# A mask-and-multiply kernel on one core: masks made in place, seven chunks an instruction, and TensorE looping over single chunks

## Chip, cores and metric

The kernel runs on 1 core of one Trainium2 chip. The metric is the device time of one execution in microseconds (us). Engines are named as in the profile: PE is TensorE (PEld its weight loads, PEldq and PEq its sequencer), DVE is VectorE, POOL is GpSimd and SP is SyncE.

## What is computed

`x` is a 1024 x 12500 matrix of int32 zeros and ones, `W` a 12500 x 16 matrix of float32:

```python
m = (x0 > 0).astype(W.dtype)          # 1024 x 12500
s = m @ W                             # 1024 x 16
q = m @ jnp.sum(W * W, axis=-1)       # 1024
return 0.5 * (jnp.sum(s * s, axis=-1) - q)
```

## The kernel before

The 12500 fields lie on the 128 partitions in 97 whole chunks (a chunk is 128 fields by 1024 batch columns of `x`, transposed on the host), and the 84 fields that are left are packed into two partial chunks of 64 and 32 rows. `W` is stored as three bf16 parts whose sum stands for the float32 value, and each part has a 17th column with the matching part of -0.5 times the row's sum of squares; so the moving operand of every product is 3 x 17 = 51 columns of `wq_parts`. The mask of a chunk is the stationary operand: a chunk is eight tiles of 128 batch columns, tile `j` is loaded as PE weights (LDWEIGHTS) and one MATMUL adds to PSUM bank `j` of `acc`. The banks are never emptied before the end.

**Stages.** SP loads `w` and then `x_plain` as int32 in two loads (the two partial chunks with 8 chunks, then 4 chunks). From then on POOL loads with a cast from int32 to bf16: four loads of 14 chunks into the two buffers `x_half` in turn (L139), a block of 8 chunks (L129), and then the last 21 chunks (the tail) split by batch column: `x_trunk` holds seven of the eight tiles in loads of 8, 6, 4, 2 and 1 chunks (L147), `x_last` the eighth tile in loads of 10, 6, 3 and 2 (L153). A load into a buffer in use waits until DVE has made all masks of the 14 chunks before it, because the masks lie elsewhere.

**DVE** prepares `wq_parts` in 11 steps (L166 to L185), makes `mask_left`, and then makes one mask for each two chunks (L188) into `masks`, a ring of two slots; before each it waits until PE has used the slot (`mask_used`).

**PE** runs the two partial chunks, then 19 turns of a hardware loop (L288) of two slots of two chunks, 32 LDWEIGHTS and 32 MATMULs a turn, and for the trunk five turns of a second loop (L304) with 28 of each. All go through one helper, so all are L269. Mask addresses are constants in both loops, since the slots are; the address of a chunk's weights depends on the turn:

```python
pe.wait_ge(mask_ready, turn * RING + (s + 1))          # L290
for c in range(PAIR):
    weights = weights_of(turn * (RING * PAIR) + (s * PAIR + c))
    for j in range(TILES):
        a = c * BATCH + j * P
        last = product(j, masks[:, s, a:a + P], weights)
```

The 21 products of the eighth tile are written out one by one, with constant addresses. When the trunk's last product is done DVE adds the parts of seven banks (L239), halves the squares (L249), and only then makes the masks of `x_last`; PE multiplies these, DVE closes the eighth tile (L239, L262), and SP stores 4 KB.

Of the kernel before, what the change touches and what calls it, by code (L numbers as in the profile page):

```python
# [7 lines left out]
ALU = mybir.AluOpType  # L8
# [27 lines left out]
PLAIN_LOADS = [8, 4]  # L36
# [3 lines left out]
BLOCKS = [(0, 0, 8)]  # L40

PAIR = 2
RING = 2
PLAIN_PAIRS = PLAIN // PAIR
HALF_PAIRS = HALF // PAIR
PAIRS = MAIN // PAIR


TRUNK_LOADS = [8, 6, 4, 2, 1]
TRUNK_PAIRS = TAIL // PAIR  # L50
# [3 lines left out]
def build(nc: bass.Bass, x: bass.AP, W: bass.AP, out: bass.AP):  # L54

    FACTORS = W.shape[2]
    COLS = FACTORS + 1
    assert MAIN == PLAIN + 2 * TURNS * HALF + sum(k for _, _, k in BLOCKS) and PAIRS % RING == 0
    assert TRUNK_PAIRS % RING == 0 and sum(TRUNK_LOADS) == sum(LAST_LOADS) == TRUNK_PAIRS * PAIR + 1 == TAIL

    with ExitStack() as ctx:  # L61
# [7 lines left out]
        x_half = [sb(f"x_half{h}", [P, HALF * BATCH], BF16) for h in range(2)]  # L69
        masks = sb("masks", [P, RING, PAIR * BATCH], BF16)  # L70
        x_trunk = sb("x_trunk", [P, TAIL * TRUNK], BF16)
        x_last = sb("x_last", [P, TAIL * P], BF16)
        mask_last = sb("mask_last", [P, TAIL * P], BF16)
        mask_left = sb("mask_left", [P, LEFT], BF16)
        w = sb("w", [P, ALL_CHUNKS, FACTORS], F32)
        w_rest = sb("w_rest", [P, ALL_CHUNKS, FACTORS], F32)
        w_sq = sb("w_sq", [P, ALL_CHUNKS, FACTORS], F32)
        q = sb("q", [P, ALL_CHUNKS], F32)
        q_half = sb("q_half", [P, ALL_CHUNKS], F32)
        q_rest = sb("q_rest", [P, ALL_CHUNKS], F32)  # L80
# [10 lines left out]
        block_loaded = [sem(f"block_loaded{n}") for n in range(len(BLOCKS))]  # L91
# [3 lines left out]
        left_ready = sem("left_ready")  # L95
        mask_ready = sem("mask_ready")

        mask_used = sem("mask_used")
# [5 lines left out]
        PREP_STEPS = 11  # L104
        CLOSE_STEPS = 5

        def block_start(n):
            return PLAIN + 2 * TURNS * HALF + sum(k for _, _, k in BLOCKS[:n])

# [15 lines left out]
        def _(pool):  # L125
            def load_block(n):
                h, c, k = BLOCKS[n]
                at = LEFT + block_start(n) * BATCH
                pool.dma_start(x_half[h][:, c * BATCH:(c + k) * BATCH],  # L129
                             x[:, at:at + k * BATCH]).then_inc(block_loaded[n], 16)  # L130


            pool.wait_ge(plain_loaded[0], 16)
            for b in range(2 * TURNS):
                if b >= 2:

                    pool.wait_ge(mask_ready, PLAIN_PAIRS + (b - 1) * HALF_PAIRS)
                at = LEFT + (PLAIN + b * HALF) * BATCH
                pool.dma_start(x_half[b % 2][:, :], x[:, at:at + HALF * BATCH]).then_inc(half_loaded[b % 2], 16)  # L139


            pool.wait_ge(mask_ready, PLAIN_PAIRS + (2 * TURNS - 1) * HALF_PAIRS)
            load_block(0)
# [13 lines left out]
        def _(dve):  # L157

            def w_part(t):
                return wq_parts[:, :, t, 0:FACTORS]  # L160

            def q_part(t):
                return wq_parts[:, :, t, FACTORS]

            dve.wait_ge(w_loaded, 16)
            nc.vector.tensor_copy(w_part(0), w[:, :, :]).then_inc(prep_done, 1)  # L166
            nc.vector.tensor_tensor(w_sq[:, :, :], w[:, :, :], w[:, :, :], ALU.mult).then_inc(prep_done, 1)  # L167
            dve.wait_ge(prep_done, 1)
            nc.vector.tensor_tensor(w_rest[:, :, :], w[:, :, :], w_part(0), ALU.subtract).then_inc(prep_done, 1)  # L169
            dve.wait_ge(prep_done, 3)  # L170
            nc.vector.tensor_copy(w_part(1), w_rest[:, :, :]).then_inc(prep_done, 1)  # L171
            dve.wait_ge(prep_done, 4)
            nc.vector.tensor_tensor(w_part(2), w_rest[:, :, :], w_part(1), ALU.subtract).then_inc(prep_done, 1)  # L173

            nc.vector.tensor_reduce(q[:, :], w_sq[:, :, :], AX_X, ALU.add).then_inc(prep_done, 1)  # L175
            dve.wait_ge(prep_done, 6)
            nc.vector.tensor_scalar(q_half[:, :], q[:, :], -0.5, None, ALU.mult).then_inc(prep_done, 1)
            dve.wait_ge(prep_done, 7)
            nc.vector.tensor_copy(q_part(0), q_half[:, :]).then_inc(prep_done, 1)
            dve.wait_ge(prep_done, 8)  # L180
            nc.vector.tensor_tensor(q_rest[:, :], q_half[:, :], q_part(0), ALU.subtract).then_inc(prep_done, 1)
            dve.wait_ge(prep_done, 9)
            nc.vector.tensor_copy(q_part(1), q_rest[:, :]).then_inc(prep_done, 1)
            dve.wait_ge(prep_done, 10)
            nc.vector.tensor_tensor(q_part(2), q_rest[:, :], q_part(1), ALU.subtract).then_inc(prep_done, 1)  # L185
# [4 lines left out]
            def pair_mask(slot, h, c):  # L190
                src = x_half[h][:, c * BATCH:(c + PAIR) * BATCH]
                make_mask(masks[:, slot, :], src).then_inc(mask_ready, 1)

            dve.wait_ge(plain_loaded[0], 16)
            make_mask(mask_left[:, :], x_plain[:, 0:LEFT]).then_inc(left_ready, 1)

            k = 0
            for n, count in enumerate(PLAIN_LOADS):
                dve.wait_ge(plain_loaded[n], 16)
                for _ in range(count // PAIR):  # L200
                    a = LEFT + k * PAIR * BATCH
                    dve.wait_ge(mask_used, k + 1)
                    make_mask(masks[:, k % RING, :], x_plain[:, a:a + PAIR * BATCH]).then_inc(mask_ready, 1)
                    k += 1

            with dve.Fori(0, TURNS, 1) as turn:
                for h in range(2):
                    dve.wait_ge(half_loaded[h], (turn + 1) * 16)
                    for n in range(HALF_PAIRS):
                        k = h * HALF_PAIRS + n  # L210

                        dve.wait_ge(mask_used, turn * (2 * HALF_PAIRS) + (PLAIN_PAIRS + k + 1))  # L212
                        pair_mask((PLAIN_PAIRS + k) % RING, h, n * PAIR)

            for b, (h, c, count) in enumerate(BLOCKS):
                dve.wait_ge(block_loaded[b], 16)
                for n in range(count // PAIR):
                    k = block_start(b) // PAIR + n
                    dve.wait_ge(mask_used, k + 1)
                    pair_mask(k % RING, h, c + n * PAIR)  # L220

            c = 0
            for n, count in enumerate(TRUNK_LOADS):
                dve.wait_ge(trunk_loaded[n], 16)
                while count:
# [133 lines left out]
```

## Time and profile before

| what | value |
|---|---|
| median of 3 runs | 129.26 us (129.11 to 129.28) |
| the profiled execution's own time | 129.02 us |
| its span, first to last instruction | 127.1 us |
| mean granted TensorE clock | 0.718 |
| read from HBM | 52.06 MB, 410 GB/s over the span |
| PE, PEld, DVE busy | 38.2, 32.9, 50.7 us |

The span is what the rows below are timed in, in us from its start; 1.9 us of the execution lie outside it. Busy times are sums over an engine's instructions and say nothing on what they waited for. Register, branch and semaphore instructions do not count as busy; the view of a source line lists them, under the name of the engine's sequencer.

### The profile page before, as it was taken

To read this page: it belongs to the slowest core of one execution; us is meant where nothing else is said; L and a number is where in the kernel's file an instruction comes from. 1 tells how busy PE (TensorE), PEld (TensorE's weight loads), DVE (VectorE), ACT (ScalarE), POOL (GpSimd) and SP (SyncE) were. 2 spreads that over 40 slices of the span, in tenths; PEclk is the share of its full clock that TensorE was granted. 3 is DMA by queue.
4 is the path that set the end of the run, shared out by engine and by line. 5 is a ranking of instruction groups with operands and counts; after the bars stand their busy time and mean duration, and the time that the engine had idled before them with its cause. 6 is when DMAs were issued, how large, how long until landed. Compare 5 with 4: busy or idle time off the path is not lost.

```text
span 127.1 us, 1939 instructions
## 1 busy us (share of the span) xinstructions
PE 38.2 (30%) x792; PEld 32.9 (26%) x792; DVE 50.7 (40%) x71; POOL 7.8 (6%) x18
## 2 busy tenths in 40 slices
PE   0000015740008600058100284000970810815552
PEld 0000014630008500057100273000850800705441
DVE  0399979910017500068000482001751601532572
POOL 0000040000000100000100006900000000000000
PEclk9999999999999965557755559555586555555555
DMA  4999799797979797979797979697899999999980
GB/s 110 507 395 496 341 438 334 171 262 171 280 153 280 153 280 153 280 153 280 153 280 153 280 153 289 144 280 148 191 248 204 217 217 191 217 213 205 209 150 1
DMA packets 2594, 29.81 MB, mean 235 GB/s; under 512 B 416, under 2 KB 928, under 8 KB 1440
## 3 DMA queue, kind: packets, MB, share of 16 engines
q0 software_dynamic: 2016, 22.28, 82.9%
q1 hardware_dynamic: 576, 7.50, 14.3%
q8 instruction: 1, 0.02, 0.0%
q14 instruction: 1, 0.01, 0.0%
HBM read 52.06 MB, written 0.00 MB: 410 GB/s over the span
## 4 chain that ended last, share of the span: by engine, by line
DMA 82%; DVE 6%; PE 6%; issue 2%; POOL 2%; SPq 0%; DVEq 0%
DMA x_half<-x_dram 39%; DMA x_trunk<-x_dram 32%; DMA x_plain<-x_dram 11%; PE acc L269 6%; DVE masks L188 5%; POOL x_trunk L147 1%; DVE sums L239 1%; POOL x_half L129 0%; DVE mask_last L188 0%; SPq L114 0%; DVE sums L249 0%; DVE halves L262 0%; DVEq L212 0%; DVEq L61 0%
## 5 line engine op out<-in xcount | busy, mean ns | idle before, releaser
L269 PE MATMUL acc<-wq_parts,masks 128*128 x755 | 36.1, 213 | 66.6 <-DVE masks L188 65.9
L269 PEld LDWEIGHTS acc<-wq_parts,masks 128*128 128x128 bf16 x755 | 31.4, 114 | 71.3 <-issue 70.9
L188 DVE TENSOR_SCALAR masks<-x_half 128x2048 bf16<-128x2048 bf16 x32 | 21.7, 693 | 53.4 <-DMA x_half<-x_dram 49.2
L188 DVE TENSOR_SCALAR masks<-x_trunk 128x1792 bf16<-128x1792 bf16 (+1 forms) x11 | 6.4, 604 | 13.8 <-DMA x_trunk<-x_dram 12.9
L188 DVE TENSOR_SCALAR masks<-x_plain 128x2048 bf16<-128x2048 int32 x6 | 7.0, 1224 | 0.6 <-PE acc L269 0.6
L269 PE MATMUL acc<-wq_parts,mask_left 64*128 64x51 bf16 (+1 forms) x16 | 0.6, 216 | 18.4 <-DVE mask_left L188 18.4
L139 POOL DMA_DIRECT2D x_half<-x_dram x4 | 2.4, 593 | 58.1 <-DVE masks L188 42.5
L269 PEld LDWEIGHTS acc<-wq_parts,mask_left 64*128 64x128 bf16 (+1 forms) x16 | 0.4, 109 | 18.5 <-DVE wq_parts L185 18.4
L166 DVE CAST wq_parts<-w 128x1584 bf16<-128x1584 f32 x1 | 1.8, 1803 | 5.2 <-DMA w<-W_dram 5.2
L147 POOL DMA_DIRECT2D x_trunk<-x_dram x5 | 2.7, 557 | 0.0
L153 POOL DMA_DIRECT2D x_last<-x_dram x4 | 2.2, 602 | 0.0
L269 PE MATMUL acc<-wq_parts,mask_last 128*128 128x51 bf16 x21 | 1.6, 223 | 1.4 <-DVE mask_last L188 1.3
L173 DVE TENSOR_TENSOR wq_parts<-w_rest,wq_parts 128x1584 bf16<-128x1584 f32 x1 | 1.8, 1809 | 0.0
L171 DVE CAST wq_parts<-w_rest 128x1584 bf16<-128x1584 f32 x1 | 1.8, 1805 | 0.0
L169 DVE TENSOR_TENSOR w_rest<-w,wq_parts 128x1584 f32<-128x1584 f32 x1 | 1.8, 1803 | 0.0
L167 DVE TENSOR_TENSOR w_sq<-w 128x1584 f32<-128x1584 f32 x1 | 1.8, 1798 | 0.0
L175 DVE TENSOR_REDUCE q<-w_sq 128x99 f32<-128x1584 f32 x1 | 1.8, 1796 | 0.0
L269 PEld LDWEIGHTS acc<-wq_parts,mask_last 128*128 128x128 bf16 x21 | 1.1, 117 | 1.9 <-DVE mask_last L188 1.6
L129 POOL DMA_DIRECT2D x_half<-x_dram x1 | 0.5, 527 | 16.5 <-DVE masks L188 16.5
L188 DVE TENSOR_SCALAR mask_last<-x_last 128x1280 bf16<-128x1280 bf16 (+3 forms) x4 | 1.3, 333 | 0.3
L239 DVE TENSOR_REDUCE sums<-acc 128x119 f32<-128x357 f32 (+1 forms) x2 | 0.7, 370 | 0.9 <-PE acc L269 0.9
L188 DVE TENSOR_SCALAR mask_left<-x_plain 128x768 bf16<-128x768 int32 x1 | 0.7, 718 | 0.0
(13 smaller groups left out, 3.2 us busy)
## 6 DMA issues: line engine op xcount, KB each, us to landing
x_half<-x_dram POOLq DMA_DIRECT2D x4, 3584.0 KB, 27.8
x_plain<-x_dram SPq DMA_DIRECT2D x1, 4480.0 KB, 14.6
x_plain<-x_dram SPq DMA_DIRECT2D x1, 2048.0 KB, 21.0
x_half<-x_dram POOLq DMA_DIRECT2D x1, 2048.0 KB, 20.5
x_trunk<-x_dram POOLq DMA_DIRECT2D x1, 1792.0 KB, 29.5
x_trunk<-x_dram POOLq DMA_DIRECT2D x1, 1344.0 KB, 34.8
x_trunk<-x_dram POOLq DMA_DIRECT2D x1, 896.0 KB, 38.6
w<-W_dram SPq DMA_DIRECT2D x1, 792.0 KB, 4.4
```

Source lines behind the costliest of these rows:

```text
L139: pool.dma_start(x_half[b % 2][:, :], x[:, at:at + HALF * BATCH]).then_inc(half_loaded[b % 2], 16)
L147: pool.dma_start(x_trunk[:, c * TRUNK:(c + k) * TRUNK], x[:, at:at + k * TRUNK]).then_inc(trunk_loaded[n], 16)
L153: pool.dma_start(x_last[:, c * P:(c + k) * P], x[:, at:at + k * P]).then_inc(last_loaded[n], 16)
L166: nc.vector.tensor_copy(w_part(0), w[:, :, :]).then_inc(prep_done, 1)
L167: nc.vector.tensor_tensor(w_sq[:, :, :], w[:, :, :], w[:, :, :], ALU.mult).then_inc(prep_done, 1)
L169: nc.vector.tensor_tensor(w_rest[:, :, :], w[:, :, :], w_part(0), ALU.subtract).then_inc(prep_done, 1)
L171: nc.vector.tensor_copy(w_part(1), w_rest[:, :, :]).then_inc(prep_done, 1)
L173: nc.vector.tensor_tensor(w_part(2), w_rest[:, :, :], w_part(1), ALU.subtract).then_inc(prep_done, 1)
L175: nc.vector.tensor_reduce(q[:, :], w_sq[:, :, :], AX_X, ALU.add).then_inc(prep_done, 1)
L188: return nc.vector.tensor_scalar(dst, src, 0.0, None, ALU.is_gt)
L239: return nc.vector.tensor_reduce(sums[:, j:j + k, :], acc[:, j:j + k, 0:PARTS * COLS].rearrange("p j (t f) -> p j f t", t=PARTS), AX_X, AL ...
L269: return nc.tensor.matmul(acc[:, j, 0:PARTS * COLS], mask, weights, start=start, stop=stop, skip_group_check=True)
```

## The change

Four things change. Masks overwrite the data they are made from (`x_ring`, `x_trunk`, `x_last`), seven chunks by one instruction, and DVE waits for PE nowhere; the plain chunks are 4 + 4 with a mask buffer of their own, and the block becomes `REST`, 12 chunks. A load into the ring waits for PE's `chunk_used` where it waited for DVE's masks. PE has one loop turn for one chunk in every loop, waits once a chunk, addresses the masks through the loop variable, and runs 19 of the 21 products of the eighth tile in a loop of one product a turn. `W` gets its 17th column in float32, so that three parts are split off all 17 columns at once: 6 steps on DVE for 11.

```diff
-PLAIN_LOADS = [8, 4]
+PLAIN_LOADS = [4, 4]
 PLAIN = sum(PLAIN_LOADS)
...
-BLOCKS = [(0, 0, 8)]
-PAIR = 2
-RING = 2
-PLAIN_PAIRS = PLAIN // PAIR
-HALF_PAIRS = HALF // PAIR
-PAIRS = MAIN // PAIR
+ROUND = 2 * HALF
+REST = MAIN - PLAIN - TURNS * ROUND
...
         x_plain = sb("x_plain", [P, LEFT + PLAIN * BATCH], I32)
-        x_half = [sb(f"x_half{h}", [P, HALF * BATCH], BF16) for h in range(2)]
-        masks = sb("masks", [P, RING, PAIR * BATCH], BF16)
+        mask_plain = sb("mask_plain", [P, PLAIN * BATCH], BF16)
+        mask_left = sb("mask_left", [P, LEFT], BF16)
+        x_ring = sb("x_ring", [P, ROUND * BATCH], BF16)
...
-        mask_left = sb("mask_left", [P, LEFT], BF16)
...
-            def load_block(n):
-                h, c, k = BLOCKS[n]
-                at = LEFT + block_start(n) * BATCH
-                pool.dma_start(x_half[h][:, c * BATCH:(c + k) * BATCH],
-                             x[:, at:at + k * BATCH]).then_inc(block_loaded[n], 16)
...
             pool.wait_ge(plain_loaded[0], 16)
             for b in range(2 * TURNS):
                 if b >= 2:
 
-                    pool.wait_ge(mask_ready, PLAIN_PAIRS + (b - 1) * HALF_PAIRS)
-                at = LEFT + (PLAIN + b * HALF) * BATCH
-                pool.dma_start(x_half[b % 2][:, :], x[:, at:at + HALF * BATCH]).then_inc(half_loaded[b % 2], 16)
...
-            pool.wait_ge(mask_ready, PLAIN_PAIRS + (2 * TURNS - 1) * HALF_PAIRS)
-            load_block(0)
+                    pool.wait_ge(chunk_used, PLAIN + (b - 1) * HALF)
+                at, h = LEFT + (PLAIN + b * HALF) * BATCH, b % 2 * HALF * BATCH
+                pool.dma_start(x_ring[:, h:h + HALF * BATCH],
+                               x[:, at:at + HALF * BATCH]).then_inc(half_loaded[b % 2], 16)
+            pool.wait_ge(chunk_used, PLAIN + (2 * TURNS - 1) * HALF)
+            at = LEFT + (MAIN - REST) * BATCH
+            pool.dma_start(x_ring[:, 0:REST * BATCH], x[:, at:at + REST * BATCH]).then_inc(rest_loaded, 16)
...
-            def w_part(t):
-                return wq_parts[:, :, t, 0:FACTORS]
-            def q_part(t):
-                return wq_parts[:, :, t, FACTORS]
             dve.wait_ge(w_loaded, 16)
-            nc.vector.tensor_copy(w_part(0), w[:, :, :]).then_inc(prep_done, 1)
-            nc.vector.tensor_tensor(w_sq[:, :, :], w[:, :, :], w[:, :, :], ALU.mult).then_inc(prep_done, 1)
+            plain_w = w[:, :, 0:FACTORS]
+            nc.vector.scalar_tensor_tensor(out=w_sq[:, :, :], in0=plain_w, scalar=-0.5, in1=plain_w, op0=ALU.mult,
+                                           op1=ALU.mult).then_inc(prep_done, 1)
             dve.wait_ge(prep_done, 1)
-            nc.vector.tensor_tensor(w_rest[:, :, :], w[:, :, :], w_part(0), ALU.subtract).then_inc(prep_done, 1)
+            nc.vector.tensor_reduce(w[:, :, FACTORS], w_sq[:, :, :], AX_X, ALU.add).then_inc(prep_done, 1)
+            dve.wait_ge(prep_done, 2)
+            nc.vector.tensor_copy(wq_parts[:, :, 0, :], w[:, :, :]).then_inc(prep_done, 1)
             dve.wait_ge(prep_done, 3)
-            nc.vector.tensor_copy(w_part(1), w_rest[:, :, :]).then_inc(prep_done, 1)
+            nc.vector.tensor_tensor(w_rest[:, :, :], w[:, :, :], wq_parts[:, :, 0, :],
+                                    ALU.subtract).then_inc(prep_done, 1)
             dve.wait_ge(prep_done, 4)
-            nc.vector.tensor_tensor(w_part(2), w_rest[:, :, :], w_part(1), ALU.subtract).then_inc(prep_done, 1)
-            nc.vector.tensor_reduce(q[:, :], w_sq[:, :, :], AX_X, ALU.add).then_inc(prep_done, 1)
-            dve.wait_ge(prep_done, 6)
...
-            nc.vector.tensor_copy(q_part(1), q_rest[:, :]).then_inc(prep_done, 1)
-            dve.wait_ge(prep_done, 10)
-            nc.vector.tensor_tensor(q_part(2), q_rest[:, :], q_part(1), ALU.subtract).then_inc(prep_done, 1)
+            nc.vector.tensor_copy(wq_parts[:, :, 1, :], w_rest[:, :, :]).then_inc(prep_done, 1)
+            dve.wait_ge(prep_done, 5)
+            nc.vector.tensor_tensor(wq_parts[:, :, 2, :], w_rest[:, :, :], wq_parts[:, :, 1, :],
+                                    ALU.subtract).then_inc(prep_done, 1)
...
-            def pair_mask(slot, h, c):
-                src = x_half[h][:, c * BATCH:(c + PAIR) * BATCH]
-                make_mask(masks[:, slot, :], src).then_inc(mask_ready, 1)
             dve.wait_ge(plain_loaded[0], 16)
...
-            k = 0
-            for n, count in enumerate(PLAIN_LOADS):
+            c = 0
+            for n, k in enumerate(PLAIN_LOADS):
                 dve.wait_ge(plain_loaded[n], 16)
-                for _ in range(count // PAIR):
-                    a = LEFT + k * PAIR * BATCH
-                    dve.wait_ge(mask_used, k + 1)
-                    make_mask(masks[:, k % RING, :], x_plain[:, a:a + PAIR * BATCH]).then_inc(mask_ready, 1)
-                    k += 1
+                make_mask(mask_plain[:, c * BATCH:(c + k) * BATCH],
+                          x_plain[:, LEFT + c * BATCH:LEFT + (c + k) * BATCH]).then_inc(mask_ready, k)
+                c += k
+            def ring_mask(c, k):
+                part = x_ring[:, c * BATCH:(c + k) * BATCH]
+                make_mask(part, part).then_inc(mask_ready, k)
 
             with dve.Fori(0, TURNS, 1) as turn:
                 for h in range(2):
                     dve.wait_ge(half_loaded[h], (turn + 1) * 16)
-                    for n in range(HALF_PAIRS):
-                        k = h * HALF_PAIRS + n
-                        dve.wait_ge(mask_used, turn * (2 * HALF_PAIRS) + (PLAIN_PAIRS + k + 1))
-                        pair_mask((PLAIN_PAIRS + k) % RING, h, n * PAIR)
-            for b, (h, c, count) in enumerate(BLOCKS):
-                dve.wait_ge(block_loaded[b], 16)
-                for n in range(count // PAIR):
-                    k = block_start(b) // PAIR + n
-                    dve.wait_ge(mask_used, k + 1)
-                    pair_mask(k % RING, h, c + n * PAIR)
+                    ring_mask(h * HALF, HALF // 2)
+                    ring_mask(h * HALF + HALF // 2, HALF // 2)
+            dve.wait_ge(rest_loaded, 16)
+            ring_mask(0, REST // 2)
+            ring_mask(REST // 2, REST - REST // 2)
 
             c = 0
             for n, count in enumerate(TRUNK_LOADS):
                 dve.wait_ge(trunk_loaded[n], 16)
-                while count:
-                    k = min(PAIR, count)
-                    dve.wait_ge(mask_used, PAIRS + c // PAIR + 1)
-                    make_mask(masks[:, c // PAIR % RING, 0:k * TRUNK],
-                              x_trunk[:, c * TRUNK:(c + k) * TRUNK]).then_inc(mask_ready, 1)
+                for k in ([count // 2] * 2 if count > 2 else [count]):
+                    part = x_trunk[:, c * TRUNK:(c + k) * TRUNK]
+                    make_mask(part, part).then_inc(mask_ready, k)
                     c += k
-                    count -= k
 
             def last_mask(n):
                 c, k = sum(LAST_LOADS[:n]), LAST_LOADS[n]
                 dve.wait_ge(last_loaded[n], 16)
-                make_mask(mask_last[:, c * P:(c + k) * P], x_last[:, c * P:(c + k) * P]).then_inc(last_ready, 1)
+                make_mask(x_last[:, c * P:(c + k) * P], x_last[:, c * P:(c + k) * P]).then_inc(last_ready, k)
 
...
+            def chunk_products(chunk, masks, place, tiles, stop=False):
+                pe.wait_ge(mask_ready, chunk + 1)
+                weights = weights_of(chunk)
+                for j in range(tiles):
+                    last = product(j, masks[:, bass.ds(place * (tiles * P) + j * P, P)], weights, stop=stop)
+                return last
...
-                last.then_inc(mask_used, 1)
                 at += share
 
-            with pe.Fori(0, PAIRS // RING, 1) as turn:
-                for s in range(RING):
-                    pe.wait_ge(mask_ready, turn * RING + (s + 1))
-                    for c in range(PAIR):
-                        weights = weights_of(turn * (RING * PAIR) + (s * PAIR + c))
-                        for j in range(TILES):
-                            a = c * BATCH + j * P
-                            last = product(j, masks[:, s, a:a + P], weights)
-                    last.then_inc(mask_used, 1)
-            def trunk_products(slot, c, weights, stop=False):
-                for j in range(TRUNK_TILES):
-                    a = c * TRUNK + j * P
-                    last = product(j, masks[:, slot, a:a + P], weights, stop=stop)
-                return last
-            with pe.Fori(0, TRUNK_PAIRS // RING, 1) as turn:
-                for s in range(RING):
-                    pe.wait_ge(mask_ready, turn * RING + (PAIRS + s + 1))
-                    for c in range(PAIR):
-                        last = trunk_products(s, c, weights_of(turn * (RING * PAIR) + (MAIN + s * PAIR + c)))
-                    last.then_inc(mask_used, 1)
-            pe.wait_ge(mask_ready, PAIRS + TRUNK_PAIRS + 1)
-            trunk_products(TRUNK_PAIRS % RING, 0, weights_of(CHUNKS - 1), stop=True).then_inc(acc_done, 1)
-            c = 0
-            for n, k in enumerate(LAST_LOADS):
-                pe.wait_ge(last_ready, n + 1)
-                for _ in range(k):
-                    last = product(TRUNK_TILES, mask_last[:, c * P:(c + 1) * P], weights_of(MAIN + c),
-                                   stop=c == TAIL - 1)
-                    c += 1
+            with pe.Fori(0, PLAIN, 1) as c:
+                chunk_products(c, mask_plain, c, TILES).then_inc(chunk_used, 1)
+            with pe.Fori(0, TURNS, 1) as turn:
+                with pe.Fori(0, ROUND, 1) as c:
+                    chunk_products(turn * ROUND + (c + PLAIN), x_ring, c, TILES).then_inc(chunk_used, 1)
+            with pe.Fori(0, REST, 1) as c:
+                chunk_products(c + (MAIN - REST), x_ring, c, TILES).then_inc(chunk_used, 1)
+            with pe.Fori(0, TAIL - 1, 1) as c:
+                chunk_products(c + MAIN, x_trunk, c, TRUNK_TILES)
+            chunk_products(CHUNKS - 1, x_trunk, TAIL - 1, TRUNK_TILES, stop=True).then_inc(acc_done, 1)
+            LOOP = TAIL - LAST_LOADS[-1]
+            with pe.Fori(0, LOOP, 1) as c:
+                pe.wait_ge(last_ready, c + 1)
+                product(TRUNK_TILES, x_last[:, bass.ds(c * P, P)], weights_of(c + MAIN))
+            pe.wait_ge(last_ready, TAIL)
+            for c in range(LOOP, TAIL):
+                last = product(TRUNK_TILES, x_last[:, c * P:(c + 1) * P], weights_of(MAIN + c), stop=c == TAIL - 1)
             last.then_inc(acc_done, 1)
 
...
-    w = np.ascontiguousarray(np.concatenate(w_laid, axis=1))
+    w = np.concatenate(w_laid, axis=1)
+    w = np.ascontiguousarray(np.concatenate([w, np.zeros_like(w[:, :, 0:1])], axis=2))
```

## Rows read from the trace of the kernel before

**Rows 1.** The page's slices of DMA share, and the chain's shares.

```profile
DMA  4999799797979797979797979697899999999980
...
DMA 82%; DVE 6%; PE 6%; issue 2%; POOL 2%; SPq 0%; DVEq 0%
```

**Rows 2.** The chain in order of time: start us, length us, what.

```profile
16.08 21.36 DMA x_half<-x_dram
...
38.27 0.14 issue
38.41 0.89 PE acc L269 x16
...
43.52 27.77 DMA x_half<-x_dram
...
121.27 0.50 PE acc L269 x7
121.77 0.02 issue
121.79 0.54 DVE sums L239
...
123.04 0.05 issue
...
124.45 0.28 PE acc L269 x2
...
125.24 0.01 DVEq L61
```

**Rows 3.** Instructions in order of time, 43 to 55 us: start, us, what.

```profile
43.52 0.53 POOL L139 DMA_DIRECT2D x_half<-x_dram  x1 [26.13 <-DVE masks L188]
54.47 0.69 DVE L188 TENSOR_SCALAR masks<-x_half 128x2048 bf16<-128x2048 bf16 x1 [11.24 <-DMA x_half<-x_dram]
```

**Rows 4.** One stage by windows: us, PE busy (x), PEld, DVE, POOL, clock, DMA share.

```profile
37.40:54.40 17.00, 4.87 (x112) 4.27 (x112) 4.76 (x7) 0.53 (x1) 0.73 1.00 216
```

**Rows 5.** PE's sequencer at the loop's line L288, whole span: ns min/median/max.

```profile
L288 PEldq COMPARE_BRANCH  x19: 76/208/225, 21.7 to 101.5; - x19
```

**Rows 6.** The same line in one turn, 21.5 to 22.3 us.

```profile
L288 PEldq ALU_OP  x1: 32/32/32, 21.6 to 21.6; - x1
L288 PEldq COMPARE_BRANCH  x1: 225/225/225, 21.7 to 21.7; - x1
L288 PEldq FUSED_REGOPS  x1: 50/50/50, 22.0 to 22.0; - x1
```

**Rows 7.** The product's line L269, whole span: its register instructions.

```profile
L269 PEldq FUSED_REGOPS  x96: 55/55/74, 20.2 to 120.5; - x96
```

**Rows 8.** L269 and L290 between 20.2 and 20.6 us.

```profile
L269 PEldq FUSED_REGOPS  x2: 55/55/55, 20.2 to 20.3; - x2
...
L290 PEldq ALU_OP  x1: 42/42/42, 20.5 to 20.5; - x1
```

**Rows 9.** Instructions in order of time, the start: preparation of the weights.

```profile
5.16 1.80 DVE L166 CAST wq_parts<-w 128x1584 bf16<-128x1584 f32 x1 [5.16 <-DMA w<-W_dram]
...
17.58 0.72 DVE L188 TENSOR_SCALAR mask_left<-x_plain 128x768 bf16<-128x768 int32 x1
```

**Rows 10.** Groups by form: busy us, mean ns of one, idle before.

```profile
L188 DVE TENSOR_SCALAR masks<-x_half 128x2048 bf16<-128x2048 bf16 x32 | 21.7, 693 | 53.4 <-DMA x_half<-x_dram 49.2 <-PE acc L269 3.6
L188 DVE TENSOR_SCALAR masks<-x_plain 128x2048 bf16<-128x2048 int32 x6 | 7.0, 1224 | 0.6 <-PE acc L269 0.6
...
L188 DVE TENSOR_SCALAR mask_last<-x_last 128x1280 bf16<-128x1280 bf16 x1 | 0.5, 485 | 0.0
```

**Rows 11.** DMA issues: KB each (as written), us to landing.

```profile
x_plain<-x_dram SPq DMA_DIRECT2D x1, 4480.0 KB, 14.6
...
w<-W_dram SPq DMA_DIRECT2D x1, 792.0 KB, 4.4
```

**Rows 12.** DVE's sequencer at its own loop's line L206, whole span.

```profile
L206 DVEq COMPARE_BRANCH  x2: 50/53/56, 59.5 to 93.5; - x2
```

More of the change, by code:

```diff
@@ L39 @@
 TURNS = 2
-BLOCKS = [(0, 0, 8)]
-PAIR = 2
-RING = 2
-PLAIN_PAIRS = PLAIN // PAIR
-HALF_PAIRS = HALF // PAIR
-PAIRS = MAIN // PAIR
+ROUND = 2 * HALF
+REST = MAIN - PLAIN - TURNS * ROUND
 TRUNK_LOADS = [8, 6, 4, 2, 1]
-TRUNK_PAIRS = TAIL // PAIR
 LAST_LOADS = [10, 6, 3, 2]
 def build(nc: bass.Bass, x: bass.AP, W: bass.AP, out: bass.AP):
[L56 to L59, printed above, removed]
+    COLS = W.shape[2]
+    FACTORS = COLS - 1
+    assert 0 < REST <= HALF and sum(TRUNK_LOADS) == sum(LAST_LOADS) == TAIL
     with ExitStack() as ctx:
@@ L68, in build @@
         x_plain = sb("x_plain", [P, LEFT + PLAIN * BATCH], I32)
-        x_half = [sb(f"x_half{h}", [P, HALF * BATCH], BF16) for h in range(2)]
-        masks = sb("masks", [P, RING, PAIR * BATCH], BF16)
+        mask_plain = sb("mask_plain", [P, PLAIN * BATCH], BF16)
+        mask_left = sb("mask_left", [P, LEFT], BF16)
+        x_ring = sb("x_ring", [P, ROUND * BATCH], BF16)
         x_trunk = sb("x_trunk", [P, TAIL * TRUNK], BF16)
         x_last = sb("x_last", [P, TAIL * P], BF16)
-        mask_last = sb("mask_last", [P, TAIL * P], BF16)
-        mask_left = sb("mask_left", [P, LEFT], BF16)
-        w = sb("w", [P, ALL_CHUNKS, FACTORS], F32)
-        w_rest = sb("w_rest", [P, ALL_CHUNKS, FACTORS], F32)
+        w = sb("w", [P, ALL_CHUNKS, COLS], F32)
+        w_rest = sb("w_rest", [P, ALL_CHUNKS, COLS], F32)
         w_sq = sb("w_sq", [P, ALL_CHUNKS, FACTORS], F32)
-        q = sb("q", [P, ALL_CHUNKS], F32)
-        q_half = sb("q_half", [P, ALL_CHUNKS], F32)
-        q_rest = sb("q_rest", [P, ALL_CHUNKS], F32)
         wq_parts = sb("wq_parts", [P, ALL_CHUNKS, PARTS, COLS], BF16)
@@ L90, in build @@
         half_loaded = [sem(f"half_loaded{h}") for h in range(2)]
-        block_loaded = [sem(f"block_loaded{n}") for n in range(len(BLOCKS))]
+        rest_loaded = sem("rest_loaded")
         trunk_loaded = [sem(f"trunk_loaded{n}") for n in range(len(TRUNK_LOADS))]
@@ L96, in build @@
         mask_ready = sem("mask_ready")
-        mask_used = sem("mask_used")
+        chunk_used = sem("chunk_used")
         last_ready = sem("last_ready")
@@ L102, in build @@
         out_stored = sem("out_stored")
-        PREP_STEPS = 11
+        PREP_STEPS = 6
         CLOSE_STEPS = 5
-        def block_start(n):
-            return PLAIN + 2 * TURNS * HALF + sum(k for _, _, k in BLOCKS[:n])
         block = ctx.enter_context(nc.Block())
@@ L172, in _ @@
             dve.wait_ge(prep_done, 4)
-            nc.vector.tensor_tensor(w_part(2), w_rest[:, :, :], w_part(1), ALU.subtract).then_inc(prep_done, 1)
-            nc.vector.tensor_reduce(q[:, :], w_sq[:, :, :], AX_X, ALU.add).then_inc(prep_done, 1)
-            dve.wait_ge(prep_done, 6)
-            nc.vector.tensor_scalar(q_half[:, :], q[:, :], -0.5, None, ALU.mult).then_inc(prep_done, 1)
-            dve.wait_ge(prep_done, 7)
-            nc.vector.tensor_copy(q_part(0), q_half[:, :]).then_inc(prep_done, 1)
@@ L180, in _ @@
-            dve.wait_ge(prep_done, 8)
-            nc.vector.tensor_tensor(q_rest[:, :], q_half[:, :], q_part(0), ALU.subtract).then_inc(prep_done, 1)
-            dve.wait_ge(prep_done, 9)
-            nc.vector.tensor_copy(q_part(1), q_rest[:, :]).then_inc(prep_done, 1)
-            dve.wait_ge(prep_done, 10)
-            nc.vector.tensor_tensor(q_part(2), q_rest[:, :], q_part(1), ALU.subtract).then_inc(prep_done, 1)
+            nc.vector.tensor_copy(wq_parts[:, :, 1, :], w_rest[:, :, :]).then_inc(prep_done, 1)
```

## The prediction

> **What bounds the kernel now.** I read the page first. DMA engines are nearly always busy, and 82% of the chain that ended last is DMA [rows 1]. The chain in order of time says the same: one load waits for the one before it, and compute is only what lies between a landing and the next issue [rows 2]. A load of 14 chunks takes 17.0 us when the queue is full: one lands at 37.44, the next just before DVE starts on it at 54.47 [rows 2, 3]; that is 1.21 us a chunk. In such a 17.0 us PE is busy 4.87 us and DVE 4.76 us [rows 4]. So before the change a chunk may cost PE up to 1.21 us and nobody sees it. The load that overwrites a buffer is issued at 43.52, 11 us before the queue would run dry [rows 3]. Behind the last trunk product (121.77) there is a tail: 1.3 us until PE may start on the eighth tile (DVE sums first, then masks), then 21 products in 1.6 us, then 0.5 us of DVE and the store [rows 2].
>
> **What decides.** The question is whether PE's new loops stay under 1.21 us a chunk, and what they do in that tail. PE's busy time cannot tell, as it counts the matrix work, and the change adds none. I therefore looked at the sequencer's instructions on the loop's lines [rows 5 to 8].
>
> **What a loop costs the sequencer.** Three prices come from there.
> - A turn: one addition, 32 ns, and the taken branch, 208 ns at the median (76 is the exit) [rows 5, 6]. From the start of the addition (21.6) to that of the next turn's first register instruction (22.0) are 0.4 us, of which the two fill 0.257, so each leaves a gap of 0.07, or 0.05 to 0.10 with the rounding of the starts. I take 0.06: 0.032 + 0.06 + 0.208 + 0.06 = 0.36 us a turn.
> - A register instruction (FUSED_REGOPS, the arithmetic for addresses and semaphore values): 0.050 to 0.055 us [rows 6, 7] plus the same gap, 0.11 us. From below it is bounded by its bare duration, 0.055, if what follows fills the gap; the chain has 0.14 us of issue ahead of products behind one and 0.05 where products have constant addresses [rows 2], so 0.09 by that. From above: 0.3 us hold two of them with 32 other instructions [rows 8], so 0.15. I take 0.11: duration plus gap, and inside 0.09 to 0.15.
> - Any other LDWEIGHTS or MATMUL: (0.3 - 2 x 0.11) / 32 = 0.0025 us.
>
> How many register instructions are there? L269 has 96 [rows 7]. That is 19 turns x 4 chunks + 5 turns x 4 chunks: one for each chunk whose weights' address depends on the turn. Two chunks of one turn differ by a constant only, and yet each has its own. The mask addresses, constant in a slot, have none. After the change all eight mask addresses of a chunk depend on the loop variable, and they differ by the constant `j * P`. By the same pattern each gets its own. A chunk then has 9: one for loop and semaphore value, one for the weights together with tile 0, and seven for the other tiles. It is 10 if the first two addresses do not fit into one.
>
> **The change part by part, PE.**
> - Main chunk: 9 x 0.11 + 0.36 + 16 x 0.0025 = 1.39 us.
> - Trunk chunk (seven tiles): 8 x 0.11 + 0.36 + 0.03 = 1.27 us.
> - Eighth tile, a product a turn: 2 x 0.11 + 0.36 = 0.58 us.
> The matrix work of 16 products is 0.89 us [rows 2], under half a microsecond a chunk, so it hides behind the sequencer. Before, a turn was spread over 32 products; it is now paid for 8, 7 or 1.
>
> The row says 208 ns for the taken branch [rows 5]. The Trainium skill's page Advanced Engine Details and Errata, section Control Flow Timing, gives a compare-and-branch about 108 ns, and this trace does not agree. By the page's figure the some 107 turns on the path would be an estimated 10 us cheaper in sum.
>
> **DVE and preparation.** Six steps: two at the old width, 1.80 us, four at 17/16 of it, 1.91, are 11.3 us from 5.2 [rows 9], so 16.5; `mask_left` 0.7; the first plain mask of 4 chunks at most 2 x 1.224 = 2.45 us [rows 10]; so PE starts at 19.7 and has done its 8 plain chunks (11.1 us) at 30.8. The first ring load covers all of it: it lands at 37.4 - 4 x 1.21 = 32.6, as 4 fewer plain chunks lie ahead. Without that cover the 1.1 us by which `mask_left` starts earlier (16.5 for 17.58 [rows 9]) would be the gain. The 50 KB more of `w` are 0.1 us. The first plain load shrinks from 4480 KB [rows 11] by 4 chunks, so POOL issues its first ring load 4.8 us earlier; other loads keep the DMA engines full there before and after, so that is worth nothing. A mask of seven chunks: 2048 columns take 0.693 and 1280 take 0.485 [rows 10], 0.27 ns a column, so 7168 take 2.1 us; 3.5 x 0.693 = 2.4 bounds it above. That a mask overwrites its source no row shows; at twice the rate it would be 1.0 us, at half of it 4.2, so 1 less or 2.1 more at each of two landings where PE waits and one where it nearly does; I take no change, as the rows of masks are all of one operation with bf16 in and out. The waits of DVE on PE (3.6 us [rows 10]) go, off the path.
>
> **The wait that is moved.** POOL's ring loads now wait for PE's products, not for masks. What is queued behind each wait on POOL is all that remains to be loaded, at the third one the rest, five trunk and four last loads. A restarted queue costs 2.5 us ahead of its bytes: `w` took 4.4 us for 792 KB, of which 1.9 at 1.21 us for 512 KB [rows 11]. So a load of 14 into an idle queue is 19.5 us.
>
> **The sum**, in us from the span's start:
> - half 1: lands 32.6, mask 2.1, 0.14 issue: PE 34.8, and 14 x 1.39 = 19.5, so 54.3. Before that the second half landed at 49.6: the queue has run dry, for the first time.
> - load 3 issued at 54.3 lands 73.8. PE has done half 2 at 73.8, and waits for the mask until 76.0; done 95.5.
> - load 4 issued at 73.8 lands 93.3, mask at 95.5: PE goes on, done 115.0.
> - rest (12 chunks) issued at 95.5, lands 112.5, masked 114.4 in time; PE 115.0 + 16.7 = 131.7. The trunk has landed by 135, ahead of PE.
> - trunk: 20 x 1.27 + 0.4 = 25.8, so 157.5; 1.3 to the first mask of the eighth tile; 19 x 0.58 = 11.0, so 169.8.
> - close: 0.28 + 0.51, then 1.86 for the store (127.1 - 125.24) [rows 2]: span 172.4. With the 1.92 us outside the span 174.4, against 129.02; the median of runs is 0.24 above the profiled one. I predict 175.
>
> **Rivals.**
> - The tile offsets cost nothing (they are folded into the instruction): 2 register instructions, 0.62 us a chunk, PE keeps pace with DMA, the trunk ends at 121.8 as now, and then come 1.3 + 11.0 + 2.65 + 1.92: 138.7. For it: nothing in the rows; against it: the 96 [rows 7]. 0.09.
> - Gaps are filled, register instructions cost 0.055: 0.90 us a chunk, the ring is refilled just in time, and PE ends with the rest at 111, the trunk at 128.7, the eighth tile (19 x 0.47) at 138.9: 144. For it: 32 instructions pass in 0.08 us behind two of them [rows 8]. Against it: 0.14 against 0.05 in the chain. 0.08. The Trainium skill (Advanced Engine Details and Errata, Sequencer Loop) says that other engine instructions can be queued while the sequencer executes a control instruction; but a weight load needs the address just computed.
> - A short loop's branch is cheap. DVE's loop is shorter than PE's and its branch takes 53 ns [rows 12]. If PE's falls by 0.1 with the body, a turn is 0.26, a chunk 1.29, and the same sum gives 167. Against it: these are two engines, and nothing in the rows ties the 208 ns to the body. 0.10. The Trainium skill's figure above would also come out here.
> - Ten register instructions, or 0.13 to 0.15 each: 185 to 206. 0.18, of which 0.06 above 195.
> - Not slower: the sequencer runs ahead of the array, so turns and addresses hide behind products that are queued. Place: the eighth tile, where 19 turns must fit in the present 1.6 us, below 0.09 us each, less than one branch. Then DMA sets the end as now: 129. 0.02.
>
> **Numbers.** My own sum, 0.53 (160 to 182). The range takes in the second to fourth rivals but for the top of the last: 142 to 195, which leaves out 0.09 + 0.06 + 0.02. A difference below 0.2% cannot be told from none here. Faster 0.01, same 0.01, slower 0.98.
>
> **What the next profile would show.** L269 with some 700 to 900 register instructions, DMA share falling to zero for some us ahead of each ring load from the third, PE's products spread evenly at 1.3 to 1.5 us for eight, POOL's issues at 54, 74 and 96, and the eighth tile over 10 us or more. If FUSED_REGOPS at L269 count about 100 to 200, the first rival holds, and I am wrong by 36 us.

## The result, and the profile after

The changed kernel takes 194.84 us (median of 6 runs, 194.61 to 195.87) against 129.28 us before: 1.509 times as long, 95% interval 1.507 to 1.512 (the ratio is estimated from all runs; that of the two medians is 1.507). Forecast were 175 us in a range of 142 to 195. The sign and the bottleneck came out as written, the size did not: the change cost 65.6 us and not 46. The median itself stands at the very top of the range; scaled to the 129.26 us that the forecast started from (1.509 x 129.26 = 195.1), the time lies just above it.

In the page after, DMA has fallen from 82% of the chain to 44% [rows 1], PE has risen from 6% to 30%, and issue from 2% to 18%: time in which the engine, here nearly always PE, waits for nothing that the profile shows. The slices of DMA share show the queue running dry ahead of ring loads from the third on, and empty over most of the last quarter.

```profile
span 192.5 us, 2866 instructions
...
DMA  6999988998009895098945999999991000000000
...
DMA 44%; PE 30%; issue 18%; DVE 5%; POOL 2%; SPq 0%; DVEq 0%
```

The view of the products' line (L228, which answers to L269) over the whole span of after, with ns min/median/max of each kind, and the line of the ring's loop (L257, which answers to L288):

```profile
L228 PEldq FUSED_REGOPS  x767: 46/46/79, 19.3 to 189.4; - x192
...
L228 PE MATMUL acc<-wq_parts,x_ring x544: 201/223/226, 35.0 to 144.4; 128*128 x182
...
L228 PEldq ALU_OP  x51: 36/36/36, 125.5 to 189.6; - x51
```

```profile
L257 PEldq FUSED_REGOPS  x56: 127/128/138, 31.5 to 123.5; - x56
L257 PEldq ALU_OP  x56: 36/36/36, 35.9 to 124.7; - x56
L257 PEldq COMPARE_BRANCH  x56: 76/208/214, 36.0 to 124.8; - x56
```

96 register instructions [rows 7] have become 767: 76 x 8 + 20 x 7 + 19. The products appear on PE in groups of eight, one chunk each, with half a microsecond of issue ahead of every group (instructions in order of time in after: start, us, what):

```profile
34.98 1.13 PE L228 MATMUL acc<-wq_parts,x_ring 128*128 x8 [3.79 <-DVE x_ring L160]
36.60 1.12 PE L228 MATMUL acc<-wq_parts,x_ring 128*128 x8 [0.49 <-issue]
38.21 1.12 PE L228 MATMUL acc<-wq_parts,x_ring 128*128 x8 [0.48 <-issue]
39.81 1.11 PE L228 MATMUL acc<-wq_parts,x_ring 128*128 x8 [0.48 <-issue]
41.40 1.11 PE L228 MATMUL acc<-wq_parts,x_ring 128*128 x8 [0.48 <-issue]
```

From one group to the next are 1.60 us, where DMA delivers a chunk in 1.21. Sixteen products took 0.89 us before [rows 2]; eight take 1.12 now, as they leave the sequencer one by one (the experiments below show that this is the cause). POOL's issues in after show the wait that was moved, and the last rows the loop of one product a turn:

```profile
57.20 0.53 POOL L120 DMA_DIRECT2D x_ring<-x_dram  x1 [44.73 <-PE acc L228]
79.60 1.97 POOL L120 DMA_DIRECT2D x_ring<-x_dram  x1 [21.87 <-PE acc L228]
102.42 0.53 POOL L126 DMA_DIRECT2D x_ring<-x_dram  x1 [20.85 <-PE acc L228]
...
176.65 0.20 PE L228 MATMUL acc<-wq_parts,x_last 128*128 x1 [1.55 <-DVE x_last L160]
177.36 0.20 PE L228 MATMUL acc<-wq_parts,x_last 128*128 x1 [0.51 <-DVE x_last L160]
178.11 0.20 PE L228 MATMUL acc<-wq_parts,x_last 128*128 x1 [0.54 <-issue]
178.82 0.20 PE L228 MATMUL acc<-wq_parts,x_last 128*128 x1 [0.50 <-issue]
```

### The profile page after: what moved, and what is told of

Read it like the earlier page. It is cut to its first block, busy times and chain, and to the rows that moved or that the text cites. A ratio compares the mean times of both kernels' runs of the same rounds, so it can differ in the third digit from the quotient of the medians.

```text
span 192.5 us, 2866 instructions
## 1 busy us (share of the span) xinstructions
PE 109.6 (57%) x792; PEld 80.7 (42%) x792; DVE 43.8 (23%) x37; POOL 10.6 (6%) x18
## 4 chain that ended last, share of the span: by engine, by line
DMA 44%; PE 30%; issue 18%; DVE 5%; POOL 2%; SPq 0%; DVEq 0%
PE acc L228 30%; DMA x_ring<-x_dram 22%; DMA x_trunk<-x_dram 18%; DMA x_plain<-x_dram 5%; DVE x_ring L160 3%; POOL x_trunk L130 1%; DVE sums L198 0%; DVE x_last L160 0%; DVE x_trunk L160 0%; POOL x_ring L126 0%; SPq L101 0%; DVE y L212 0%; DVE halves L221 0%; DVEq L194 0%; DVEq L177 0%
## 5 line engine op out<-in xcount | busy, mean ns | idle before, releaser
L228 PE MATMUL acc<-wq_parts,x_ring 128*128 x544 | 75.6, 223 | 37.8 <-issue 29.3
L228 PEld LDWEIGHTS acc<-wq_parts,x_ring 128*128 x544 | 56.6, 104 | 56.9 <-issue 45.6
L160 DVE TENSOR_SCALAR x_ring<-x_ring 128x7168 bf16<-128x7168 bf16 (+1 forms) x10 | 19.3, 1974 | 82.8 <-DMA x_ring<-x_dram 82.8
L228 PE MATMUL acc<-wq_parts,x_trunk 128*128 (+1 forms) x147 | 20.4, 220 | 10.1 <-issue 10.1
L228 PEld LDWEIGHTS acc<-wq_parts,x_trunk 128*128 (+1 forms) x147 | 14.9, 105 | 15.5 <-issue 12.1
L228 PE MATMUL acc<-wq_parts,mask_plain 128*128 x64 | 8.9, 223 | 4.5 <-issue 2.8
L228 PE MATMUL acc<-wq_parts,mask_left 64*128 64x51 bf16 (+1 forms) x16 | 0.6, 217 | 17.2 <-DVE mask_left L160 17.2
L228 PE MATMUL acc<-wq_parts,x_last 128*128 (+1 forms) x21 | 4.1, 205 | 10.9 <-issue 8.8
L228 PEld LDWEIGHTS acc<-wq_parts,mask_plain 128*128 x64 | 6.7, 104 | 6.7 <-issue 5.4
L160 DVE TENSOR_SCALAR x_trunk<-x_trunk 128x1792 bf16<-128x1792 bf16 (+3 forms) x8 | 5.9, 770 | 13.4 <-DMA x_trunk<-x_dram 13.4
L228 PEld LDWEIGHTS acc<-wq_parts,mask_left 64*128 64x128 bf16 (+1 forms) x16 | 0.4, 109 | 17.3 <-DVE wq_parts L156 17.2
L228 PEld LDWEIGHTS acc<-wq_parts,x_last 128*128 (+1 forms) x21 | 2.1, 106 | 12.9 <-issue 12.9
L160 DVE TENSOR_SCALAR mask_plain<-x_plain 128x4096 bf16<-128x4096 int32 x2 | 4.5, 2286 | 0.0
```

The source lines that it names most:

```text
L160: return nc.vector.tensor_scalar(dst, src, 0.0, None, ALU.is_gt)
L228: return nc.tensor.matmul(acc[:, j, 0:PARTS * COLS], mask, weights, start=start, stop=stop, skip_group_check=True)
```

## The experiments

### Is it the addresses? Eight, four or no register addresses among a chunk's tiles

Both kernels leave turns, waits, loads and masks alone; their products for tiles below `n` are those of a wrong mask.

```diff
                 for j in range(tiles):
-                    last = product(j, masks[:, bass.ds(place * (tiles * P) + j * P, P)], weights, stop=stop)
+                    if j < n:     # n = 8 in one kernel, 4 in the other
+                        tile = mask_plain[:, j * P:(j + 1) * P]
+                    else:
+                        tile = masks[:, bass.ds(place * (tiles * P) + j * P, P)]
+                    last = product(j, tile, weights, stop=stop)
```

With n = 8: 

> The changed kernel with one edit: in the loops over whole and trunk chunks every stationary tile is read at a constant address (the tiles of the first plain chunk's mask), so it computes products of the wrong masks; loops, turns, waits, loads and masks are unchanged, and the 8 (7) register instructions a chunk for mask addresses fall to 1, for the weights. My theory (register instructions for the tiles' addresses, 0.124 us each in the trace of after, bound PE): a chunk takes 0.72 us for 1.60, PE keeps pace with DMA, the trunk ends near 122, then the loop of one product a turn as it is: 142 us. Rival 1, the turn and its wait cost most: the chunk stays over 1.2 us, 175 us or more. Rival 2, PE's array itself is slower in this kernel (223 ns a matmul): no change, 195.

With n = 4: 

> As the kernel with constant tiles, but only tiles 0 to 3 of a chunk at constant addresses (wrong masks for these), tiles 4 to 7 as in the changed kernel: 5 register instructions a chunk at the products' line for 8. My theory: linear in their number, 1.60 - 4 x 0.124 = 1.11 us a chunk (trunk 1.02), so PE stays just under DMA's 1.21 but refills come late: 161 us. Rival 1 (the turn costs most): above 180. A threshold at 1.21 us a chunk would put it near 142, as for all tiles constant.

Measured: 141.49 us with none (ratio to before 1.098, 1.095 to 1.101) and 167.35 us with four (1.298, 1.295 to 1.302). First the kernel with none, then the one with four: for each the register instructions at the products' line, and then PE's products in order of time (24 are three chunks; 4 + 4 are one).

```profile
L228 PEldq FUSED_REGOPS  x115: 46/46/79, 19.4 to 136.3; - x115
```

```profile
38.43 1.87 PE L228 MATMUL acc<-wq_parts,mask_plain 128*128 x24 [0.17 <-issue]
40.49 1.87 PE L228 MATMUL acc<-wq_parts,mask_plain 128*128 x24 [0.18 <-issue]
```

```profile
L228 PEldq FUSED_REGOPS  x479: 46/46/88, 19.3 to 162.2; - x160
```

```profile
41.06 0.35 PE L228 MATMUL acc<-wq_parts,mask_plain 128*128 x4 [0.45 <-issue]
41.24 0.57 PE L228 MATMUL acc<-wq_parts,x_ring 128*128 x4
42.27 0.35 PE L228 MATMUL acc<-wq_parts,mask_plain 128*128 x4 [0.47 <-issue]
```

A ring chunk takes 1.60, 1.21 and 0.69 us with eight, four and no register addresses. At 0.69 PE keeps pace with DMA, and 53 of the 66 us are gone, though a turn with its wait is still paid for each chunk; both rivals fall. The effect is not proportional: the first four removed save 0.10 us each, the other four 0.13. My figure for the middle kernel missed by 6 us: I had expected 1.11 us a chunk, and at 1.21, just what DMA delivers, two of its three refills went out some 2 us after the queue had run dry (issued at 51.78 and 92.39; the one at 68.72 was in time).

### Is it the turns? Two chunks a turn

```diff
-                with pe.Fori(0, ROUND, 1) as c:
-                    chunk_products(turn * ROUND + (c + PLAIN), x_ring, c, TILES).then_inc(chunk_used, 1)
+                with pe.Fori(0, ROUND // 2, 1) as t:
+                    for c in (t * 2, t * 2 + 1):
+                        chunk_products(turn * ROUND + (c + PLAIN), x_ring, c, TILES).then_inc(chunk_used, 1)
```

and likewise in the loops over plain, rest and trunk chunks. 

> The changed kernel with two chunks a turn in all PE loops over chunks, everything else kept, each chunk with its own wait and its own addresses. My theory: it saves half a turn (0.36/2) a chunk and little else, 1.40 us for 1.60: 179 us. Rival 1 (turns cost most, whatever the addresses): near half of all, a chunk of 0.9, 155 us or less.

Measured: 183.27 us (1.422, 1.416 to 1.428).

```profile
37.97 1.09 PE L228 MATMUL acc<-wq_parts,x_ring 128*128 x8 [0.55 <-issue]
39.25 1.12 PE L228 MATMUL acc<-wq_parts,x_ring 128*128 x8 [0.19 <-issue]
40.87 1.12 PE L228 MATMUL acc<-wq_parts,x_ring 128*128 x8 [0.50 <-issue]
```

Two chunks take 2.90 us, 1.45 each. Half a turn is worth 0.15 us, less than the 0.18 expected. The second chunk of a turn has a plain ALU_OP of its own at the products' line (79 there, 28 more than in after), and the first register instruction of a turn takes 145 ns for 128; the rest of the difference was not taken apart. Turns are a real cost, some 0.3 us a chunk where the addresses are 0.9.

### The tail alone

```diff
-            with pe.Fori(0, LOOP, 1) as c:
-                pe.wait_ge(last_ready, c + 1)
-                product(TRUNK_TILES, x_last[:, bass.ds(c * P, P)], weights_of(c + MAIN))
+            for n, k in enumerate(LAST_LOADS[:-1]):
+                c = sum(LAST_LOADS[:n])
+                pe.wait_ge(last_ready, c + k)
+                for c in range(c, c + k):
+                    product(TRUNK_TILES, x_last[:, c * P:(c + 1) * P], weights_of(c + MAIN))
```

> The changed kernel with only the loop of 19 turns of one product written out with constant addresses, waiting once a load. My theory: 19 turns of 0.70 us (13.3) become 1.6 us, so 183 us. Rival: the last stage waits for masks or for the accumulation, not for turns: above 190.

Measured: 182.73 us (1.418, 1.414 to 1.422). The 21 products, in one row, where they took 13.5 us in after:

```profile
176.75 1.11 PE L228 MATMUL acc<-wq_parts,x_last 128*128 128x51 bf16 x21 [1.34 <-DVE x_last L160]
```

12 us of the 66 were this loop, and nothing hid it. It is also what was left over in the kernel with no register addresses, which kept the loop.

### What a register instruction costs: its number or its length?

The first register instruction of a ring turn is 128 ns long in after, that of a chunk's first two addresses 79, and the others 46, where before the median at the products' line was 55 and the longest 74 [rows 7]. To see whether the length counts, each tile's instruction was given a second address to work out:

```diff
-                weights = weights_of(chunk)
+                flat = wq_parts[:, :, :, :].rearrange("p c t f -> p (c t f)")
                 for j in range(tiles):
+                    weights = flat[:, bass.ds(chunk * (PARTS * COLS) + 2 * j, PARTS * COLS)]
```

> The changed kernel with the weights' address too computed anew for each tile (tile j reads 51 columns shifted by 2j, so the products are of wrong weights). The number of register instructions a chunk stays 9; seven of them hold the arithmetic of two addresses instead of one. Turns, waits, loads and masks are unchanged. Theory L (a register instruction is the longer the more operations it holds: 46 ns for one address, 79 for two in the trace of after): 7 x 0.033 = 0.23 us more a chunk, 1.83 us in the ring for 1.60, so 214 us. Rival (only the number of register instructions counts, each with a fixed price): no change, 194 to 196.

Measured: 210.70 us (1.634, 1.630 to 1.639), with the number unchanged:

```profile
L228 PEldq FUSED_REGOPS  x767: 74/74/78, 19.3 to 205.5; - x192
```

and its products in order of time:

```profile
51.19 1.31 PE L228 MATMUL acc<-wq_parts,x_ring 128*128 x8 [0.48 <-issue]
52.98 1.16 PE L228 MATMUL acc<-wq_parts,x_ring 128*128 x7 [0.48 <-issue]
```

The chunk takes 1.79 us, 0.19 more: 7 x 0.028, just what the instructions grew by (46 to 74 ns; I had expected 79). A fixed price for each is refuted.

### What the other parts of the change do, without PE's loops

Three kernels: the changed one with every mask address constant and only two turns of 28 ring chunks left ("two turns"); the same with no loop on PE at all ("no loop"); and the kernel before with nothing but the 17th column.

```diff
-                    last = product(j, masks[:, bass.ds(place * (tiles * P) + j * P, P)], weights, stop=stop)
+                    a = place * (tiles * P) + j * P
+                    last = product(j, masks[:, a:a + P], weights, stop=stop)
...
-            with pe.Fori(0, PLAIN, 1) as c:
+            for c in range(PLAIN):
...
-                with pe.Fori(0, ROUND, 1) as c:
+                for c in range(ROUND):
```

The loops over rest and trunk chunks are written out likewise, and the eighth tile's as in the section on the tail; in the kernel with no loop the two turns are too.

Two turns: 

> The changed kernel with all mask addresses constant and right: PE keeps one loop, two turns of the 28 ring chunks written out, and all else is written out; in-place masks of seven chunks, the moved wait, per-chunk waits and the 17th column stay. My theory (only PE's loops cost; the other parts of the change are hidden behind DMA): 128.5 to 129.3, no difference from before beyond 0.3%. Rival (the moved wait or masks of seven chunks cost on their own): 130.5 or more, with the third ring load issued after 49 us. The change's own promise (shorter waits on DVE and preparation): below 128.

No loop: 

> As the one with two turns of 28 chunks, but PE has no loop at all: 792 products written out, no register instruction, about 1600 instructions. My theory: same time as that one, 128.5 to 129.3. Rival (a long program costs: its instructions must be fetched, beside loads that fill the DMA engines): over 130, with PE gaps between written-out products and more bytes in the instruction queues.

17th column: 

> The kernel before with only the 17th column of W, split with the others: six steps on DVE for eleven. My theory: PE starts about 1 us earlier and waits for the first ring load as before, so 0 (129.1 to 129.4, at most 0.1 us from before). Rival (the start is on the path): 1 us faster, 128.2.

Measured: 129.72 us (1.0057, 1.0044 to 1.0070), 129.83 us (1.0079, 1.0065 to 1.0092) and 129.02 us (1.0019, 1.0003 to 1.0034). So 65 of the 66 us are gone with the loops over single chunks and their register addresses; the moved wait, the in-place masks and the longer PE program together cost 0.7 us, at most 0.9, in the kernel with two turns. In the kernel with two turns POOL's third ring load goes out at 40.30, 10 us before the queue would run dry:

```profile
40.30 0.53 POOL L120 DMA_DIRECT2D x_ring<-x_dram  x1 [27.97 <-PE acc L228]
```

The 1 us of preparation is hidden behind the first ring load, as forecast. But both kernels without small loops are a little slower than before, which I had not expected. Their chain ends otherwise: the last loads land later. Two more kernels ask why.

```diff
-PLAIN_LOADS = [4, 4]
+PLAIN_LOADS = [8, 4]
```

on the kernel with two turns: 

> The kernel with PE's loops written out but for two turns of 28 chunks (it took 0.6% longer than before), with plain loads of 8 and 4 chunks as before instead of 4 and 4, so the rest is 8 chunks. Its last loads landed 0.5 us later than before's. Theory F (the fetches of a longer PE program, 16 KB and 0.9 us of one DMA engine each, hold back one engine's share of the loads): nothing changes, 129.6 to 129.9. Theory P (fewer plain chunks, more through the casting queue): back at before's time, 128.9 to 129.1.

```diff
-            with pe.Fori(0, PAIRS // RING, 1) as turn:
+            for turn in range(PAIRS // RING):
...
-            with pe.Fori(0, TRUNK_PAIRS // RING, 1) as turn:
+            for turn in range(TRUNK_PAIRS // RING):
```

on the kernel before: 

> The kernel before with PE's two loops written out and nothing else changed: the same products, waits and buffers, some 1550 more instructions in PE's program. Theory F (instruction fetches): last landings 0.5 us later, 129.5 to 130.0. Theory P, or a cost of in-place masks: no change, 128.8 to 129.1, or less, as 24 taken branches go.

Measured: 129.70 us (1.0059, 1.0043 to 1.0075), so the sizes of the plain loads are not it; and 129.53 us (1.0035, 1.0023 to 1.0047), so a written-out PE program alone costs 0.45 us. A third, the kernel before with plain loads of 8 and 10 chunks, gave no time, as its buffers do not fit into SBUF. In the kernel before with its loops written out the chain now waits for the last load of `x_last`, at 124.77, while before it went through the trunk's last products. First the DMA queue of the fetches on its page (packets, MB, share of 16 engines), then its chain:

```profile
q8 instruction: 6, 0.10, 0.3%
```

```profile
83.15 41.62 DMA x_last<-x_dram
124.77 0.02 issue
124.79 0.24 DVE mask_last L188
```

Before, that queue held one packet ("1, 0.02, 0.0%"). 0.3% of 16 engines over 127.7 us are 6.1 us for six packets, an estimated 1 us of one DMA engine each. That the fetches cause the delay is argued, not shown: they were not moved by themselves, and their number alone does not give the loss, since the kernel with two turns had only four (0.2%) and lost 0.57%, more than this one with six. A written-out program explains about half of the 0.8% of the kernel without loops; what makes the other half stays open. None of the versions beats the kernel before.

## Why the prediction was wrong in size

Its steps against the trace, us from the span's start:

| step | predicted | measured |
|---|---|---|
| PE starts on half 1 | 34.8 | 34.98 |
| its first refill issued | 54.3 | 57.20 |
| next refill issued | 73.8 | 79.60 |
| rest issued | 95.5 | 102.42 |
| last trunk product done | 157.5 | 175.11 |
| from there to the eighth tile | 1.3 | 1.5 |
| 19 turns of one product | 11.0 | 13.2 |
| span | 172.4 | 192.5 |

- **What bounds, and why: right.** PE's sequencer sets the time; the first rival, no cost for tile offsets, falls with 767 instructions at the line. The count of 9 a chunk is exact in the ring. Elsewhere one plain ALU_OP comes on top (36 ns), 51 times, for 12 + 20 chunks and 19 single products, it seems where the first two addresses do not fit into one: with tile 0 at a constant address only the 19 are left.
- **The turn: right in its parts.** Its two instructions take 32 to 36 ns and 208 ns. The 0.36 us with the gaps was not measured by itself; one turn fewer for two chunks saved 0.30 us, with an ALU_OP more. The branch of a short body is not cheaper, 208 ns for a body of one product too, so the third rival falls. The Trainium skill's figure (Advanced Engine Details and Errata, Control Flow Timing), about 108 ns, does not agree with the 208 ns here either.
- **The step that failed is the price of a register instruction.** The prediction took "0.11 us" for each, "duration plus gap". Over a ring chunk, with the turn at 0.36, it is (1.60 - 0.36) / 9 = 0.138 with its product. Two things were missed. All nine were priced as those of before, 50 to 55 ns, but the two at a chunk's head are 128 and 79 ns long, it seems since they hold more arithmetic; that is 0.1 us of the 0.2 us a chunk (2 x 0.055 against 0.207), and the kernel with a second address a tile shows that length counts in full. The rest is the other seven: 1.12 us for eight products, whose last takes 0.22 by itself, are (1.12 - 0.22) / 7 = 0.13 from one product to the next, against 0.115. The instruction is shorter than I thought, 46 ns, but what lies behind it, its weight load and product, takes 0.08 us and not 0.06.
- The sum then lacks 0.21 us in each of 68 ring and rest chunks and 0.23 in each of 20 trunk chunks, 18.9 us, and 2.2 us in the last loop. Less some 1.5 us that PE waited less for masks than forecast, these are, but for half a microsecond, the 20 us between 172.4 and 192.5. The fourth rival, "0.13 to 0.15 each", with 185 to 206 us, had the right price at a chance of 0.18.
- **The upper bound was worked out and then not used.** [Rows 8] gave 0.15 for an instruction with 16 others behind it, and by that end the sum comes to some 205. The chosen value stood near the lower of the two ends, and the top of the range at 195.
- Preparation and masks: right. A mask of 7168 columns in place takes 2.03 us, against 2.1.
- The gaps in the DMA stream: right in place, too small in size, and almost free. From issue to landing the load issued at 57.20 took 20.2 us and the next one 21.1, against 19.5. Yet PE, being slower, was hardly held up by the masks of the third load: its idle time ahead of that chunk was 0.94 us where 0.48 is usual, and not the 2.2 forecast. PE's idle time that a ring mask ended is 7.5 us in all, half of that before the first ring chunk.

## What to carry to other kernels

Count what a loop makes the sequencer do for each instruction that it feeds: here every matrix product whose address comes from a register costs 0.12 to 0.14 us, three times what a product takes at a constant address (0.045, from the 21 in 1.11 us), and a taken branch 0.2 us. A hardware loop pays when its turn holds many products at constant addresses, as a ring of two slots gives, and busy time of the engine shows none of this before the change; the views of the loop's lines do. When a price lies between two ends that decide the outcome, weigh the end that contains the whole pattern, and ask what the new instructions hold that the old ones did not.

## What the runs showed of the hardware that was not expected

- The sequencer runs ahead of the array over products at constant mask addresses (before, two register instructions and 32 others in 0.3 us [rows 8], while the array takes 0.89 us for the 16 products they make [rows 2]) but not over weight loads whose address a register instruction has just made: those leave 0.13 us apart. In the kernel with four such tiles the first four removed saved less (0.10 each) than the others (0.13), which fits this but was not taken apart.
- POOL takes 0.53 us to issue a ring load, but 1.97 us at 79.60 in after and 2.09 us at 51.78 in the kernel with four constant tiles. In both, a DVE mask of 7168 columns was running, from 77.50 and from 49.79 on, for twice 2 us, and the issue ended 0.1 us after the second mask. Where a mask is nearly over little is lost: at 102.42 in after the first of two masks that began at 100.78 had some 0.4 us to go, and the issue took 0.53; a trunk issue behind it took 1.96. The Trainium skill (DMA: Bandwidth & Descriptors, SWDGE vs HWDGE vs iDMA) says that POOL writes these descriptors into SBUF, from which DVE locks it out in some of its modes; the trace agrees. Before the change POOL waited for the masks, so no load was issued beside one.

```profile
77.50 3.96 DVE L160 TENSOR_SCALAR x_ring<-x_ring 128x7168 bf16<-128x7168 bf16 x2 [23.84 <-DMA x_ring<-x_dram]
```

- TensorE's granted clock was 1.0, its 2.4 GHz level, over the whole of after, and 0.718 in the mean before. PE had products all the time after and pauses of 11 us before. It was worth nothing, as the sequencer's pace does not follow it: the taken branch took 208 ns at the median in after, and before too, from 80 to 102 us, where the granted clock was 0.58.
- The Trainium skill (Runtime: NRT & Kernel Launch, Instruction fetch mechanics) has instruction fetches as DMA transfers in blocks of 16 KiB, mostly hidden. The six packets of 0.10 MB agree in size; in the kernel before, which keeps the DMA engines full, a written-out program was 0.35% slower, so here they may not be fully hidden, though that was not shown.
